# Chunks of 8, 8, 8, 5 and 3 blocks in a masked attention kernel, with tiles of 2x640 and 4x384 columns and another way to the mean of the rows

**Profiler page.** The page is one execution under the profiler, slowest core; times in us unless marked ns, Lnnn a source line. Parts: engine busy times, 40 slices in busy tenths (PEclk is TensorE's granted clock), DMA queues, the critical chain, the costliest instruction groups (busy, mean ns, idle before and its releaser), DMA issues.

```text
span 184.0 us, 2821 instructions
## 1 busy us (share of the span) xinstructions
PE 148.8 (81%) x833; PEld 89.6 (49%) x844; DVE 129.3 (70%) x491; ACT 85.6 (47%) x344; POOL 60.0 (33%) x122
## 2 busy tenths in 40 slices
PE   0489999029999999999999999999989988888100
PEld 0379998024555655554444454444443437666000
DVE  0799994769999740079918859944979547696764
ACT  2147998239800000245692054594055288328470
POOL 4496000004888621004432623460000500760500
PEclk9999999855999999999999999999999999999755
DMA  4999999999999999999999999999999999994711
GB/s 129 328 270 213 216 214 210 213 213 213 214 216 213 214 213 214 215 213 214 212 216 212 215 215 214 214 215 214 212 213 215 212 213 216 209 204 92 309 57 59
DMA packets 11392, 38.07 MB, mean 207 GB/s; under 512 B 1264, under 2 KB 2160, under 8 KB 11376
## 3 DMA queue, kind: packets, MB, share of 16 engines
q0 software_dynamic: 9792, 33.56, 91.4%
q1 hardware_dynamic: 1440, 4.19, 6.2%
q10 hardware_dynamic: 144, 0.13, 0.3%
HBM read 69.34 MB, written 2.10 MB: 388 GB/s over the span
## 4 chain that ended last, share of the span: by engine, by line
PE 45%; DMA 27%; DVE 15%; ACT 9%; issue 3%; DVEq 0%; ACTq 0%
PE acc L1122 32%; DMA raw<-in_adj_t_dram 24%; PE spare L1109 3%; DMA xs<-in_x_dram 3%; DVE masks L843 3%; ACT acc L956 2%; PE Z L1071 2%; PE acc L1071 2%; PE acc L1157 2%; DVE masks L705 2%; PE acc L1062 2%; ACT E L570 1%; DVE z L713 1%; PE Z L1054 1%; ACT split L965 1%
## 5 line engine op out<-in xcount | busy, mean ns | idle before, releaser
L1122 PE MATMUL acc<-masks,split 128*128 128x512 bf16 x437 | 101.6, 384 | 4.3 <-DVE masks L843 3.6
L843 DVE TENSOR_SCALAR masks<-raw,w_bf 128x1024 bf16<-128x1024 bf16 (+1 forms) x160 | 59.9, 430 | 17.1 <-DMA raw<-in_adj_t_dram 13.4
L1122 PEld LDWEIGHTS acc<-masks,split 128*128 128x128 f16 x448 | 44.0, 102 | 54.2 <-DVE masks L843 6.0
L659 POOL DMA_DIRECT2D raw<-in_adj_t_dram x62 | 43.9, 729 | 73.5 <-DVE masks L843 65.7
L570 ACT ACTIVATE E<-y 128x127 f32<-128x127 f32 x59 | 17.3, 296 | 9.5 <-DVE y L402 9.4
L1157 PE MATMUL acc<-masks,split 128*128 128x256 bf16 x128 | 15.0, 273 | 1.6 <-DVE masks L843 1.5
L1157 PEld LDWEIGHTS acc<-masks,split 128*128 128x128 f16 x128 | 12.0, 98 | 4.4 <-DVE masks L843 3.0
L1020 ACT ACTIVATE hmean<-spare 128x1 f32<-128x1 f32 x1 | 0.2, 171 | 27.3 <-PE spare L1109 27.3
L386 DVE RECIPROCAL s_rden<-Z 128x4 f32<-128x4 f32 (+1 forms) x10 | 1.7, 172 | 14.0 <-PE Z L644 14.0
L1109 PEld LDWEIGHTS spare<-c_gr,H 128*128 128x128 f32 x64 | 10.2, 200 | 2.5 <-issue 0.3
L570 ACT ACTIVATION_READ_ACCUMULATOR E<-y 128x1 f32 x59 | 11.1, 188 | 0.0
(11 more groups left out here) (160 smaller groups left out, 163.5 us busy)
## 6 DMA issues: line engine op xcount, KB each, us to landing
raw<-in_adj_t_dram POOLq DMA_DIRECT2D x62, 512.0 KB, 33.2
xs<-in_x_dram SPq DMA_DIRECT2D x4, 512.0 KB, 7.4
out_dram<-xs SPq DMA_DIRECT2D x3, 512.0 KB, 3.6
raw<-in_adj_t_dram POOLq DMA_DIRECT2D x2, 256.0 KB, 45.6
raw<-in_adj_t_dram POOLq DMA_DIRECT2D x4, 128.0 KB, 46.3
out_dram<-xs SPq DMA_DIRECT2D x1, 256.0 KB, 2.0
out_dram<-xs SPq DMA_DIRECT2D x2, 128.0 KB, 1.8
masks<-in_weights_dram ACTq DMA_DIRECT2D x1, 128.5 KB, 5.2
```

The source lines that it names most:

```text
L659: eng.dma_start(raw[:, tile % SLOTS, :], adj_t[tile]).then_inc(raw_in[tile % SLOTS], 16)
L843: ins = eng.tensor_scalar(out=by_block(masks, tile % MASKS, c_i)[:, j, :], in0=by_block(raw, tile % SLOTS, c_i)[:, j, :], scalar1=0.0, sca ...
L1122: ins = nc.tensor.matmul(sums[c_i][:, I], part[:, b, :], m[:, I], start=(part is hi and b == 0), stop=(part is lo and b == NB - 1))
```

**Starting point.**

| what | value |
|---|---|
| measured time, median of 3 | 185.76 us |
| profiled execution: its own time, its span | 185.87 us, 184.0 us |
| busy: TensorE, VectorE, ScalarE, GpSimd | 148.8, 129.3, 85.6, 60.0 us |
| software DMA queue | 33.56 MB, 91.4% of 16 engines' span |
| moved in 145 to 155 us, DMA share | 213 GB/s, 1.06 |
| TensorE busy in 80 to 100 us, in 155 to 165 us | 19.95 us, 8.57 us |
| matmuls for the mean, 64 of 128x1 f32 | 8.4 us busy |
| first copy of chunk 2's sums, of chunk 3's sums | at 134.17 us, at 151.80 us |
| last tile's last mask, last matmul group's start | at 168.56 us, at 165.91 us |

**Computes.**

```python
h = jnp.maximum(_layernorm(x, axis=-1), 0.0)              # x is 4096x128
Wx = logmap0(h, c)[:, 1:] @ W_gcn
h_in = logmap0(proj(expmap0(concat([0, Wx]), c), c), c)
h = h_in @ W_att                                          # 4096x128
e = h @ a_att[:F_] + (h @ a_att[F_:]).T
att = jnp.where(adj > 0, e, MASK_FILL)                    # adj is 4096x4096, int32 of 0 and 1
att = jax.nn.softmax(att, axis=1)
emb = proj(jax.nn.elu(att @ h), c)
out = x + expmap0(jax.nn.sigmoid(logmap0(emb, c)), c)
```

**Patch.** Chunk 3 has 5 blocks and 16 tiles of 2x640 columns, chunk 4 has 3 blocks and 8 tiles of 4x384. All 32 blocks and all adjacency bytes stay; the tiles are 72 instead of 64. A source block of chunk 3 takes a matmul of 512 and one of 128 columns per half, one of chunk 4 a single one of 384. The last sums are one group, copied by ScalarE alone in two parts. The mean is taken from the f16 halves by two-column weights in chunk 0. ScalarE does all of chunk 2's phases before chunk 3's first one.

```diff
-CHUNK = [8, 8, 8, 4, 4]
+CHUNK = [8, 8, 8, 5, 3]
-PER = [TILE // (P * n) for n in CHUNK]
+PER = [2, 2, 2, 2, 4]
+WIDTH = [j * n * P for j, n in zip(PER, CHUNK)]
...
 AFTER_TILE |= {
-    (3, 1): [(2, 0)], (3, 2): [(2, 1)], (4, 1): [(3, 0)], (4, 2): [(3, 1)], (4, 4): [(2, 7)], (4, 5): [(2, 8)],
+    (3, 2): [(2, 0)], (3, 4): [(2, 1)], (4, 0): [(3, 0)], (4, 1): [(3, 1)], (4, 2): [(2, 7)], (4, 3): [(2, 8)],
     (4, 7): [(4, 0), (4, 1), (4, 2), (4, 3), (4, 4), (3, 7), (3, 8), (4, 5), (4, 6), (4, 7), (4, 8)]}
...
-SCALAR_ORDER += [(2, phase) for phase in range(6)] + [(3, 0), (2, 6), (3, 1), (2, 7), (3, 2), (2, 8)]
-SCALAR_ORDER += [(3, 3), (3, 4), (3, 5), (3, 6), (4, 0), (3, 7), (4, 1), (3, 8), (4, 2)]
-SCALAR_ORDER += [(4, phase) for phase in range(3, 9)]
+SCALAR_ORDER += [(2, phase) for phase in range(9)] + [(3, phase) for phase in range(7)]
+SCALAR_ORDER += [(4, 0), (3, 9), (4, 1), (3, 7), (4, 2), (4, 3), (3, 8)]
+SCALAR_ORDER += [(4, phase) for phase in range(4, 9)]
...
             if 0 in phases:
                 eng.wait_ge(acc_sem, acc_val)
-                if acc_src is None:
-
-                    step(eng.activation(accSo[:, 0:n * P // 2], last_sums[0], ACT.Identity, bias=hmean[:, :]), 2)
-                else:
-                    for h in range(2):
-                        I = slice(h * n * P // 2, (h + 1) * n * P // 2)
-                        step(eng.activation(accSo[:, I], acc_src[:, I], ACT.Identity, bias=hmean[:, :]))
+                for h in range(2):
+                    I = slice(halves_of[h][0] * P, (halves_of[h][-1] + 1) * P)
+                    step(eng.activation(accSo[:, I], acc_src[:, I], ACT.Identity, bias=hmean[:, :]))
...
             if 6 in phases:
                 eng.wait_ge(ta, ab + A["sig"])
-                step(square_sums(sigo, "ssq", range(n) if lean else halves_of[1][:1]))
+                if n == CHUNK[3]:
+                    square_sums(sigo, "ssq", range(3))
+                else:
+                    step(square_sums(sigo, "ssq", range(n) if lean else halves_of[1][:1]))
+            if 9 in phases:
+                step(square_sums(sigo, "ssq", range(3, n)))
...
-                        if (of, stage) == (CHUNKS - 1, 0):
-
-                            eng.wait_ge(mean_ready, 1)
-                            eng.wait_ge(half_done[1], 1)
-                            I = slice(OFFSET[of] * P + HALF // 2, OFFSET[of] * P + HALF)
-                            eng.tensor_scalar(out=accS[:, I], in0=last_sums[1], scalar1=hmean[:, 0:1], scalar2=None,
-                                              op0=ALU.add).then_inc(half_copied, 1)
...
-            def mean_products(first, last):
-
-                for b in range(first, last):
-                    ins = nc.tensor.matmul(spare[:, 0:1], H[:, b, :], col["gr"][:, b:b + 1],
-                                           start=(b == 0), stop=(b == NB - 1))
-                if last == NB:
-                    ins.then_inc(hsum_done, 1)
-
+            def mean_product(part, b):
+
+
+                return nc.tensor.matmul(spare[0:2, 0:P], inv_parts[:, b, :], part[:, b, :], start=(part is hi and b == 0),
+                                        stop=(part is lo and b == NB - 1))
...
             for b in range(NB):
                 eng.wait_ge(block_masked, b + 1)
                 m = by_block(masks, (TILE0[c_i] + b // PER[c_i]) % MASKS, c_i)[:, b % PER[c_i], :]
-                for h in range(2):
-                    for part in (hi, lo):
-                        ins = nc.tensor.matmul(last_sums[h], part[:, b, :], m[:, h * HALF // 2:(h + 1) * HALF // 2],
-                                               start=(part is hi and b == 0), stop=(part is lo and b == NB - 1))
-                    if b == NB - 1:
-                        ins.then_inc(half_done[h], 1)
-            tail_tensor(eng, CHUNK[-1], OFFSET[-1], main[-1], split=True)
+                for part in (hi, lo):
+                    ins = nc.tensor.matmul(sums[c_i], part[:, b, :], m, start=(part is hi and b == 0),
+                                           stop=(part is lo and b == NB - 1))
+            ins.then_inc(last_done, 1)
+            tail_tensor(eng, CHUNK[-1], OFFSET[-1], main[-1])
```

More of the change, by code:

```diff
@@ L38 @@
 OFFSET = [0, 0, 0, 8, 0]
-ROOM = 12
+ROOM = 13
 WIDE_N = 3
@@ L89, with build @@
 AFTER_TILE |= {
-    (3, 1): [(2, 0)], (3, 2): [(2, 1)], (4, 1): [(3, 0)], (4, 2): [(3, 1)], (4, 4): [(2, 7)], (4, 5): [(2, 8)],
+    (3, 2): [(2, 0)], (3, 4): [(2, 1)], (4, 0): [(3, 0)], (4, 1): [(3, 1)], (4, 2): [(2, 7)], (4, 3): [(2, 8)],
     (4, 7): [(4, 0), (4, 1), (4, 2), (4, 3), (4, 4), (3, 7), (3, 8), (4, 5), (4, 6), (4, 7), (4, 8)]}
 SCALAR_ORDER = [(c, phase) for c in range(2) for phase in PHASES]
-SCALAR_ORDER += [(2, phase) for phase in range(6)] + [(3, 0), (2, 6), (3, 1), (2, 7), (3, 2), (2, 8)]
-SCALAR_ORDER += [(3, 3), (3, 4), (3, 5), (3, 6), (4, 0), (3, 7), (4, 1), (3, 8), (4, 2)]
-SCALAR_ORDER += [(4, phase) for phase in range(3, 9)]
-def build(nc, x, adj_t, weights, out):
+SCALAR_ORDER += [(2, phase) for phase in range(9)] + [(3, phase) for phase in range(7)]
+SCALAR_ORDER += [(4, 0), (3, 9), (4, 1), (3, 7), (4, 2), (4, 3), (3, 8)]
+SCALAR_ORDER += [(4, phase) for phase in range(4, 9)]
+def build(nc, x, adj_wide, adj_mid, adj_last, weights, out):
     f32, bf16, f16, i32 = mybir.dt.float32, mybir.dt.bfloat16, mybir.dt.float16, mybir.dt.int32
@@ L109, in build, with adj_tile @@
     out_blocks = out.rearrange("(p b) d -> p b d", b=NB)
-    wide_quarters = adj_t.rearrange("t p (j s q i) -> t s q p j i", j=2, s=2, q=2)
-    slim_quarters = adj_t.rearrange("t p (s j q i) -> t s q p j i", s=2, j=2, q=2)
+    wide_quarters = adj_wide.rearrange("t p (j s q i) -> t s q p j i", j=2, s=2, q=2)
+    mid_pairs = adj_mid.rearrange("t p (j i) -> t p j i", j=2)
+    last_pairs = adj_last.rearrange("t p (s j i) -> t s p j i", s=2, j=2)
+    def adj_tile(tile):
+        c = max(c for c in range(CHUNKS) if TILE0[c] <= tile)
+        if c < WIDE_N:
+            return c, adj_wide[tile]
+        return c, (adj_mid if c == WIDE_N else adj_last)[tile - TILE0[c]]
     with ExitStack() as ctx:
@@ L126, in by_block @@
         def by_block(ring, slot, c):
-            return ring[:, slot, :].rearrange("p (j i) -> p j i", j=PER[c])
+            return ring[:, slot, 0:WIDTH[c]].rearrange("p (j i) -> p j i", j=PER[c])
         arena = masks[:, MASKS - 3:MASKS, :].rearrange("p s n -> p (s n)").bitcast(f32)
@@ L167, in build @@
         w_bf = sb("w_bf", [P, NB], bf16)
+        inv_f = sb("inv_f", [P, NB], f32)
+        inv_parts = sb("inv_parts", [P, NB, 2], f16)
+        hm_rows = sb("hm_rows", [2, P], f32)
+        ones_col = sb("ones_col", [2, 1], f32)
         tmm = prep(2)
@@ L208, in build @@
         sums = [acc[c % 2][:, :, :].rearrange("p h i -> p (h i)") for c in range(WIDE_N)]
-        sums += [acc[1][:, 0, :], None]
-        last_sums = [acc[0][:, h, 0:HALF // 2] for h in range(2)]
+        sums += [acc[1][:, :, :].rearrange("p h i -> p (h i)")[:, 0:CHUNK[3] * P]]
+        sums.append(acc[0][:, 0, 0:CHUNK[4] * P])
         x_in = [sem(f"x_in{g}") for g in range(XG)]
@@ L249, in build @@
         piece_in = {tile: [sem(f"piece_in{tile}_{p}") for p in range(count)] for tile, count in PIECES.items()}
-        half_done = [sem(f"half_done{h}") for h in range(2)]
-        half_copied = sem("half_copied")
+        last_done = sem("last_done")
         mm_done = sem("mm_done")
         hsum_done = sem("hsum_done")
+        inv_step = sem("inv_step")
+        inv_ready = sem("inv_ready")
+        rows_done = sem("rows_done")
+        rows_copied = sem("rows_copied")
         span_done = sem("span_done")
@@ L299, in _ @@
                 eng.wait_ge(tail_dve[-1], V[f"o{h}"])
-                B = slice(FIRST[-1] + 2 * h, FIRST[-1] + 2 * h + 2)
+                B = slice(FIRST[-1] + h * CHUNK[-1] // 2, FIRST[-1] + (h + 1) * CHUNK[-1] // 2)
                 eng.dma_start(out_blocks[:, B, :], xs[:, B, :]).then_inc(stored, 16)
@@ L324, in _ @@
                         unit(c * 2 + h, lambda k, q: wide_quarters[c * WT + k, h, q])
[L325 to L335, removed]
+                unit(2 * WIDE_N, lambda k, q: mid_pairs[k, :, :, q * 256:(q + 1) * 256])
+                u = UNITS - 1
+                with eng.Fori(0, COUNT[4]) as k:
+                    for side in range(2):
+                        eng.wait_ge(g_free, k * 2 + (u * WT + side + 1))
+                        eng.dma_start(rawG[:, :, 0:P], mid_pairs[k * 2 + side, :, :, 4 * P:5 * P]).then_inc(g_raw, 16)
+                        eng.dma_start(rawG[:, :, P:HALF], last_pairs[k, side]).then_inc(g_raw, 16)
+                stored_rows(u)
                 eng.wait_ge(stored, 16 * (CHUNKS + 1 + UNITS))
@@ L345, in Z_block @@
         def Z_block(n, b):
-            return Z[:, b // (n // 2), b % (n // 2), :]
+            h = int(b >= n // 2)
+            return Z[:, h, b - h * (n // 2), :]
```

(63 more changed lines are left out.)

**Predicted.** Adjacency transfers were taken to set the pace from about 120 us, TensorE only earlier. Transfers 0.5 plus chunk 3's charge 0.3 minus the shorter tail's 1.3 gave -0.5 us: 185.2 us, 184.4 to 186.4 in 8 of 10 cases.

**Outcome.** New time over old: 1.127, so slower.

The changed kernel takes 209.04 us (median of 6) against 185.72 us: a ratio of 1.127, 95% interval 1.125 to 1.129. It is 23.3 us slower.

A forecast was written before the change was run, and what follows sets the result against it.

The forecast's parts named there:

- The mean of the rows: TensorE in chunk 0: the new mean was put 1 to 2 us cheaper, moving no end by itself.
- TensorE bounds only the earlier chunks: Whole kernel: from about 120 us adjacency transfers set the pace and TensorE has slack.
- Chunk 3's copy at 155 to 156 us: ScalarE ends chunk 2 at 155 to 156 us, sums ready about 155.3, TensorE trails to about 170; charged 0.3 us.
- The shorter last tail: Last tail on 3 blocks instead of 4: 1.3 us saved, from mask and matmuls 0.2, phases 0.5 and 0.35, result rows 0.28.
- Eight more transfers: Adjacency loads: 76 transfers replace 68, at 0.06 us for each extra one, costing about 0.5 us.
- The way to a slower end: Chunk 3's copy 2 us later, VectorE still, chunk 4's matmuls ending at 172: 187.0 us; any slower result had 0.24.

**Why the prediction was wrong.**

It forecast 185.2 us, slightly faster; the kernel takes 209.04, 23.3 us more than before.

- **The mean of the rows was called cheaper, by 1 to 2 us of TensorE's time. This is the step that failed, and the main cause.** Put back to the old float32 products, with all else as changed, the kernel takes 192.46 us; added alone to the kernel before, it takes that one to 203.54 us. So the new mean costs 16.6 (209.04 - 192.46) to 17.6 us (203.54 against 185.99 in the same series) of the 23.3. The saving that was forecast fits a price by the 128 moving columns alone: 64 times 0.055 us is 3.5, against 5.4 for the old products. In the trace two 512-column matmuls and one product take 0.68 us where the two alone take 0.44: 0.24 us for each of 64 products, 15.6 us, against 5.4 us for the old ones. With the same operands in swapped roles (128x128 features loaded, 2 columns moving) the product costs 0.02 us, and the kernel takes 190.32 us.

  In the trace the 128x128 load starts 0.21 us before its product, under a long matmul, while the two-column load and the load behind it begin only with their own matmuls: 128 columns move in about 0.05 us by the step of the long ones (0.22 us for 512), and the rest, 0.19, is about the length of its own load and the next one (0.08 and 0.11 us). How much of it is which load was not separated, and the swap changes the rows written (2 or 128) together with the load.

  About 2 us of the mean's cost have another source, a small float32 matmul that adds its two rows and stands behind chunk 1's first tile: chunk 0's copy waits for it, 2.7 us after the last product against 0.6 before. The kernel with swapped roles has no such matmul, and its time contains that too.

  The Trainium skill, "TensorE: Matmul & The Clock Gate", section "Weight-path perf modes — Fast Weight Load (FWL) and DoubleRow", says that the fast load is on only when there are 128 weight columns that aren't float32. The trace fits: 2 columns load in 79 ns, 128 columns of the same type in 95.

- **"TensorE bounds only the earlier chunks", so that a change in chunk 0 moves no end.** Wrong for a cost, and not quite right for a saving. In the kernel before TensorE ran almost without a break (busy 28.84 us of 50 to 79 us, 27.84 of 79 to 107 us), and not only to 120 us, where slack was forecast to begin, but to 134:

```profile
108.07 26.06 PE L1122 MATMUL acc<-masks,split 128*128 128x512 bf16 x117
```

VectorE waited for transfers from 121 us on, but it was ahead of TensorE. Lateness made in chunk 0 was not made up: 11.5 us at chunk 0's copy, 11.3 us at chunk 2's. Between the kernel with the old mean and the changed one it is 10.6 us at chunk 2's copy and still 9.2 when chunk 3's sums are done (155.83 and 165.00), and then the chain of tails that follows is later as a whole. Transfers that were done at 165 us did not help. A saving in chunk 0 did reach the end in part: with the mean's roles swapped chunk 0's copy came 4.5 us earlier than with the old mean, and the kernel took 190.32 instead of 192.46 us.

- **Not foreseen: GpSimd held up by VectorE.** In the kernel before VectorE waited for each tile, and GpSimd's short operations (0.20 to 0.83 us) found gaps or got in during runs of four masks. Once TensorE or an order makes VectorE late, it does its masks in one run: 26 in a row held a GpSimd operation for 5.59 us in chunk 2's tail, and in the last chunk masks and result rows together held one for 6.51 us. With VectorE held two tiles from TensorE, the first one took 0.28 us. With chunk 3's columns moved to VectorE, the kernel with the old mean fell from 192.46 to 189.16 us, 3.3 us. With the same columns moved and the new mean kept, the stretch from chunk 3's copy to the last one also fell by 3.3 us (20.4 to 17.1). The hold-up in chunk 2's tail was in all runs with the slow mean product that left VectorE unpaced and in none with a fast one, so its price is inside those 17 us. No experiment measured it by itself, but the traces bound it: from chunk 2's copy to chunk 3's it is 22.4 us with the old mean and 27.1 in the changed kernel, 4.7 more, and 17.6 us before against 22.1 with the new mean alone, 4.5 more. So the mean's 16.6 us are about 10.6 us of late sums and nearly 5 us of this hold-up. The Trainium skill, "SBUF — State Buffer", section "Who interferes with whom", says that the two engines share a port pair under an exclusive lock that certain VectorE modes take for a whole instruction. The trace agrees that the operation ends just after VectorE stops (0.13 us), and goes further: it was held over a whole run of instructions, not one.

- **Chunk 3's copy at 155 to 156 us and TensorE's end near 170, charged with 0.3 us.** The direction was right and the size too small. With the old mean the copy came at 157.30 and the last sums ended at 171.75, 2.2 us later than before; in the trace VectorE waits for chunk 3's copy in its first stage and has nearly all of chunk 4's masks behind it. The copy of the last sums then waited for ScalarE's chunk 3 phases, a queue that the prediction never priced: 5.6 us with GpSimd's long operation in it, 2.05 with those columns on VectorE.

- **The shorter last tail, 1.3 us.** About right. From the copy's start to the end of the result rows it is 12.3 us before (169.46 to 181.78) and 11.4 after (193.02 to 204.41), 0.9 of the 1.1 that stood for this part.

- **Eight more transfers, 0.5 us.** Not tested alone. In the run with the mean's roles swapped, where chunk 3's pace is the transfers', tiles of 2x640 came about 1.54 us apart against 1.53 for five eighths of a whole tile's 2.45, so it is no more than that. It can have hardly any part in the loss.

- **The way to a slower end, 187.0 us**, named the right place (chunk 3's copy, VectorE standing still, masks and matmuls of chunk 4 ending at 172). With the mean left as before the kernel came out above it (192.46 us, and 189.16 with chunk 3's columns on VectorE), and it had nothing of the mean or of GpSimd.

**What to carry to other kernels.**

Price a small matmul that is put between long ones by the step of the group that contains it, not by its moving columns: the loads on both sides of it count, and it pays to try the large operand as the loaded one. Before an engine is called slack because a later stage is bound by transfers, see whether it runs unbroken in an earlier stage, since a cost there can reach the end in full: here 10.6 us of lateness cost 16.6. Where GpSimd does short steps of a chain that others wait for, look at what VectorE does beside them: whatever removes VectorE's waits can stop GpSimd. When a copy needs a new result, see what the operation that ends it is queued behind: one small matmul behind a tile cost about 2 us here.

**What the runs showed of the hardware that was not expected.**

- A matmul with a loaded operand of 128x2 and 128 moving f16 columns costs 0.24 us between 512-column matmuls; the same product with the 128x128 operand loaded and 2 columns moving costs 0.02.
- The 128-column remainder matmuls of chunk 3 (512 and 128 columns, both with loads of 128) cost nothing extra: the 64 pairs of the chunk run from 147.46 to 165.00 us in the changed kernel, 0.27 us for a pair, as by the columns alone.
- A GpSimd operation of 0.25 us was held for 5.1 to 6.5 us by VectorE instructions without a gap, and ended 0.13 us after the last (one of 5.14 us ended inside a run, at 167.08 us where the masks lasted to 168.17). In runs of only four masks it got in after 0.3 to 0.4 us (before the change: 0.36 and 0.40 us at 161 us). What decides between the two was not found.
